# Packed small products in place of block-diagonal ones, and biases of the last layer added by TensorE

## What was changed

In the first two layers `k_bd` and `v_bd` become plain `k` and `v`; ScalarE alone copies out the keys, and the scores and the attention products are issued for each head and board on their own rows and columns, over banks rearranged to suit. The first layer's low half of the normalized rows is split one step later in VectorE's order. In the third layer `a_bd` becomes `a`, and the products with `wh` are issued in quarters of 64x64; its projection is cut into units of 512 and 256 columns, and the product that follows in two halves with a signal each. In the last layer TensorE adds two bias rows (high and low part) at the start of the two row projections, ScalarE copies out the mapped rows and half of `v`, GpSimd makes the last addition, and ScalarE's second exponential follows the queries and keys. In all layers SyncE issues the load of the layer norm's rows a step earlier.

```diff
-def run_steps(eng, step, groups, lag):
+def run_steps(eng, step, groups, lag, ahead=0):
...
-    body = (groups - head) // 2 * 2
+    body = (groups - head - ahead) // 2 * 2
...
@@ first two layers: operands, keys, scores, attention
-        k_bd = sb("k_bd", [P, 2, KC, NB, HPC, S], F32, MOVED)
-        v_bd = sb("v_bd", [P, 2, PAIRS, 2, HH, 2, VW], F32, HELD if direct else MOVED)
+        k = sb("k", [P, 2, KC, TOK], F32, MOVED)
+        v = sb("v", [P, 2, PAIRS, 2, HPC, VW], F32, HELD if direct else MOVED)
...
-        B_Q, B_K, B_V, B_PROJ = 1, 2, 1, 3
-        B_S, B_O = 4, 6
+        B_Q, B_K, B_V, B_PROJ = 1, 0 if direct else 2, 1, 3
+        B_S, B_O = 2 if direct else 4, 6
...
-                gn = ln.group(g)
-                if g.reg is None and g.c == EarlyLoads.FIRST:
+                gn = ln.group(g.back(-1))
+                if g.reg is None and g.c == EarlyLoads.FIRST - 1:
...
+                if direct and c2.exists(groups):
+                    exponential(0)
+                if b1.exists(groups):
+                    after(act, k_in_psum, b1)
+                    evacuate_T(k, B_K, 1).then_inc(k_ready.sem, 1)
+                if direct and c2.exists(groups):
+                    exponential(1)
...
-                    for hp in range(HPC // 2, HPC):
-                        r0 = hp * HD
-                        src = ps[r0:r0 + HD, B_K, :].rearrange("p (c b t) -> p c b t", c=KC, b=NB)
-                        dst = k_bd[r0:r0 + HD, b1.slot, :, :, hp, :]
-                        for c in range(KC):
...
-                                    last = nc.tensor.matmul(
-                                        ps[b * S:(b + 1) * S, B_S + t, col:col + HPC * S],
-                                        q[:, u, c, pb * S:(pb + 1) * S], k_bd[:, u, c, pb],
-                                        start=False, stop=True, skip_group_check=True)
+                    for hp in range(HPC):
+                        mask_bank(hp)
+                    for p in range(PAIRS):
+                        for c in range(KC):
+                            col = (p * KC + c) * S
+                            for b in range(2):
+                                toks = slice((2 * p + b) * S, (2 * p + b + 1) * S)
+                                for hp in range(HPC):
+                                    r = slice(hp * HD, (hp + 1) * HD)
+                                    last = nc.tensor.matmul(ps[b * S:(b + 1) * S, B_S + hp, col:col + S],
+                                                            q[r, u, c, toks], k[r, u, c, toks],
+                                                            start=False, stop=True, skip_group_check=True)
...
+                                        r = slice(c * S, (c + 1) * S)
+                                        last = nc.tensor.matmul(
+                                            ps[b * S:(b + 1) * S, B_O + c, col:col + VW],
+                                            probT[r, u, 0, hp * PAIRS + p, b * S:(b + 1) * S],
+                                            v[r, u, p, b, hp], start=True, stop=True, skip_group_check=True)
@@ third layer
-    THIRDS = ((0, 320), (320, 384), (704, WC - 704))
+    UNITS = ((0, 0, 512), (1, 0, 512), (0, 512, 256), (0, 768, WC - 768), (1, 512, 256), (1, 768, WC - 768))
...
-                            last = nc.tensor.matmul(ps[:, B_HP[h], col:col + P],
-                                                    wh[:, p, h * D + c * P:h * D + (c + 1) * P],
-                                                    a_bd[:, p, h].rearrange("q b t -> q (b t)"), start=True, stop=True)
+                                for half in range(2):
+                                    f0 = h * D + c * P + half * S
+                                    for b in range(2):
+                                        r = slice(b * S, (b + 1) * S)
+                                        last[b] = nc.tensor.matmul(ps[half * S:(half + 1) * S, B_HP[b], col:col + S],
+                                                                   wh[r, p, f0:f0 + S], a[r, p, h], start=True, stop=True)
@@ last layer: TensorE's projection of rows
-            def project(i, g, bank):
+            def project(i, g, bank, bias=None):
+                if bias is not None:
+                    nc.tensor.matmul(ps[:, bank, :], two_ones[:], bias_rows[:, bias].unsqueeze(1).to_broadcast([P, PAIRS, D]),
+                                     start=True, stop=False, skip_group_check=True)
@@ last layer: ScalarE
+                if b1.exists(groups):
+                    after(act, m_in_psum, b1)
+                    after(act, n_ready, b1.back(2))
+                    nc.scalar.activation(m[:, b1.slot].rearrange("q h e -> q (h e)"), ps[:, B_M, :],
+                                         ACT.Copy).then_inc(m_ready.sem, 1)
...
-                    exponentials(1)
                 if b1.exists(groups):
                     after(act, q_in_psum, b1)
                     after(act, scores_in_psum, b1.back(2))
                     with_bias(q, B_Q, 0).then_inc(q_ready.sem, 1)
                     after(act, k_in_psum, b1)
                     with_bias(k, B_K, 1).then_inc(k_ready.sem, 1)
+                if c2.exists(groups):
+                    exponentials(1)
...
+                    for c in range(KC):
+                        last = nc.scalar.activation(v[c * S:(c + 1) * S, b1.slot, :, 0, :, 0:HD], heads_of_sem(0, c), ACT.Copy)
@@ last layer: VectorE
-                    nc.vector.tensor_tensor(m[:, b1.slot].rearrange("q (p h) e -> q p (h e)", p=PAIRS),
-                                            ps[:, B_M, :].rearrange("q (p n) -> q p n", p=PAIRS),
-                                            m_bias[:].unsqueeze(1).to_broadcast([P, PAIRS, D]), ALU.add).then_inc(m_ready.sem, 1)
...
-                    nc.vector.scalar_tensor_tensor(out=y[:, e.slot], in0=t[:, e.slot], scalar=0.0, in1=x_res[:, e.slot],
-                                                   op0=ALU.max, op1=ALU.add).then_inc(y_ready.sem, 1)
...
+                    for c in range(KC):
+                        last = nc.vector.tensor_copy(v[c * S:(c + 1) * S, u, :, 1, :, 0:HD], heads_of_sem(1, c))
@@ last layer: GpSimd
+                    nc.gpsimd.tensor_tensor(y[:, e.slot], t[:, e.slot], x_res[:, e.slot], ALU.add).then_inc(y_ready.sem, 1)
```

More of the change, by code:

```diff
@@ L570, in _ @@
                     split_weight(n)
-            core.wait_constants(act)
-            act.wait_ge(made.sem, MADE)
+            act.wait_ge(core.constants_ready.sem, 1)
+            if not direct:
+                act.wait_ge(made.sem, 1)
             def step(g):
@@ L601, in evacuate_v, with evacuate_T @@
                     after(act, oT_in_psum if direct else o_in_psum, b1.back(2))
-                    for par in range(2):
-                        src = ps[0:S, B_V, :].rearrange("q (p j a e) -> q p j a e", p=PAIRS, j=HH, a=2)[:, :, :, par, :]
-                        last = nc.scalar.activation(v_bd[par * S:(par + 1) * S, b1.slot, :, 0, :, par, 0:HD], src, ACT.Copy)
+                    for c in range(KC):
+                        last = nc.scalar.activation(v[c * S:(c + 1) * S, b1.slot, :, 0, :, 0:HD], heads_of_v(0, c), ACT.Copy)
                     last.then_inc(v_act_ready.sem, 1)
-                if c2.exists(groups):
+                def evacuate_T(dst, bank, n):
+                    if bq is None:
+                        return nc.scalar.activation(dst[:, b1.slot], ps[:, bank, :].rearrange("p (c t) -> p c t", c=KC), ACT.Copy)
+                    for c in range(KC):
+                        last = nc.scalar.activation(dst[:, b1.slot, c], ps[:, bank, c * TOK:(c + 1) * TOK],
+                                                    ACT.Identity, bias=b_col[:, n, c:c + 1], scale=1.0)
+                    return last
+                if not direct and c2.exists(groups):
                     exponential(0)
@@ L611, in step @@
                     after(act, scores_in_psum, b1.back(2))
-                    if bq is not None:
-                        for c in range(KC):
[L614 to L621, removed]
+                    evacuate_T(q, B_Q, 0).then_inc(q_ready.sem, 1)
+                if direct and c2.exists(groups):
+                    exponential(0)
                 if b1.exists(groups):
                     after(act, k_in_psum, b1)
-                    for hp in range(HPC // 2):
-                        r0 = hp * HD
[L627 to L635, removed]
+                    evacuate_T(k, B_K, 1).then_inc(k_ready.sem, 1)
+                if direct and c2.exists(groups):
+                    exponential(1)
                 if gn is not None:
@@ L676, in _ @@
                     rest_of_weight(n)
-            core.wait_constants(dve)
-            dve.wait_ge(made.sem, MADE)
+            dve.wait_ge(core.constants_ready.sem, 1)
+            if not direct:
+                dve.wait_ge(made.sem, 1)
             def step(g):
@@ L708, in step @@
                 if direct:
```

(90 more changed lines are left out.)

395 lines of the change are left out of this document (197 added, 198 removed).

## What the kernel has to compute

```python
h = relu(layernorm(x)); x = x + L0(h, adj)   # 8-head attention: 6 static masks, 2 heads masked by adj | eye
h = relu(layernorm(x)); x = x + L1(h, adj)   # 4-head attention, all heads masked by adj
h = relu(layernorm(x)); x = x + L2(h, adj)   # graph attention, 4 heads of 256
h = relu(layernorm(x)); x = x + L3(h, adj)   # gated graph layer, 8 heads of 32

# L0 and L1, per board and head
attn = softmax(where(mask, q @ k.T * scale, -1e9)); out = concat(attn @ v) @ Wo + bo
# L2, per board and head
Wh = h @ W.T + bW; A = tanh(where(adj, (Wh @ attn) @ Wh.T, 0)); hp = relu(A @ Wh)
ha = concat(hp) @ A_w.T; hf = h @ fc_w.T; c = sigmoid(hf @ g1.T + ha @ g2.T + gbias); out = hf * c + ha * (1 - c)
# L3, per board and head; sm = adj
m = h @ map_w.T + map_b; n = m / norm(m per head); keep = ~sm[..., 0]
p = softmax(where(sm, -1e10, q @ k.T / sqrt(32))) * keep     # q and k are made from m
A = ((n @ n.T * ~sm) > 0.1) * p
sem = h @ gmap_w.T + gmap_b
out = relu((A @ sem) @ gcn_W.T / (A.sum(-1) + 1))
```

## Where the time went without the edit

| what | value |
|---|---|
| time, median of three | 2075.4 us |
| profiled execution | 2077.76 us, span 2075.8 us |
| busy PE, DVE, ACT, POOL | 1953.7, 1450.1, 897.8, 600.1 us |
| mean granted TensorE clock | 0.985 |
| first layer: static and adjacency masks into PSUM | 23.5 + 16.4 us busy in 32 groups |
| second layer: scores, attention product | 35.0 us, 37.2 us busy in 32 groups |
| last layer: attention product, 64x64 tiles | 2048 records, 37.6 us busy |
| last layer: mask into PSUM | 256 records, 20.1 us busy |

### One profiled run, no edit

One profiled execution on the slowest core, in us unless ns is written; L12 is line 12 of the kernel. 1 busy time (PEld: TensorE's weight loads), 2 busy tenths in 40 slices (PEclk: granted clock), 3 DMA queues, 4 the chain that ended last, 5 costly groups with the idle time before them and its releaser, 6 DMA issues. The chain is left out here.

```text
span 2075.8 us, 61017 instructions
## 1 busy us (share of the span) xinstructions
PE 1953.7 (94%) x22672; PEld 1834.2 (88%) x22672; DVE 1450.1 (70%) x3183; ACT 897.8 (43%) x1866; POOL 600.1 (29%) x685
## 2 busy tenths in 40 slices
PE   7999999799999889999999999999999798888887
PEld 7888888799999789999999999999999788888886
DVE  6889998577777545555555555555555389999998
ACT  6777777555555422222322232232222244444443
POOL 4555555322222011111011111111111154544443
PEclk9999999999999999999999999999999899999998
DMA  3222222343232201110011110011111012222221
GB/s 100 77 77 62 77 70 69 113 122 93 77 93 81 81 22 32 32 32 21 26 31 31 31 31 29 18 31 31 31 31 31 26 43 61 63 61 62 66 62 58
DMA packets 149378, 113.43 MB, mean 55 GB/s; under 512 B 42945, under 2 KB 148801, under 8 KB 149313
## 3 DMA queue, kind: packets, MB, share of 16 engines
q1 hardware_dynamic: 149312, 112.52, 18.8%
HBM read 78.93 MB, written 33.55 MB: 54 GB/s over the span
## 5 line engine op out<-in xcount | busy, mean ns | idle before, releaser
L275 POOL TENSOR_TENSOR ln_rstd<-ln_var_eps,minus_half 128x2 f32<-128x2 f32 x128 | 90.8, 709 | 798.1 <-DVE ln_var_eps L268 796.9
L1705 ACT ACTIVATE l_cat_hi<-banks 128x512 fp32r<-128x512 f32 x128 | 76.5, 598 | 260.1 <-PE banks L1876 260.1
L182 PE MATMUL banks<-ln_hT_hi,square_w_hi_held 128*128 128x256 f32 x512 | 151.7, 296 | 3.2 <-DVE square_w_lo_held L658 3.2
L292 ACT ACTIVATE ln_h<-ln_x,ln_shift,ln_rstd 128x256 f32<-128x256 f32 x256 | 139.7, 597 | 31.2 <-DVE ln_shift L282 26.7
L182 PE MATMUL banks<-ln_hT_hi,l_g_w_hi 128*128 128x256 f32 x512 | 148.8, 291 | 4.1 <-PEq L1974 4.1
L182 PE MATMUL banks<-l_cat_hi,l_aw_hi 128*128 128x256 f32 x512 | 144.5, 282 | 0.0
L183 PE MATMUL banks<-ln_hT_lo,square_w_hi_held 128*128 128x256 f32 x512 | 143.0, 279 | 0.0
L184 PE MATMUL banks<-ln_hT_hi,square_w_lo_held 128*128 128x256 f32 x512 | 142.6, 279 | 0.0
L184 PE MATMUL banks<-ln_hT_hi,l_g_w_lo 128*128 128x256 f32 x512 | 142.5, 278 | 0.0
L183 PE MATMUL banks<-ln_hT_lo,l_g_w_hi 128*128 128x256 f32 x512 | 142.5, 278 | 0.0
L183 PE MATMUL banks<-l_cat_lo,l_aw_hi 128*128 128x256 f32 x512 | 141.7, 277 | 0.0
(11 more groups left out here) (238 smaller groups left out, 6678.2 us busy)
## 6 DMA issues: line engine op xcount, KB each, us to landing
hidden<-y SPq DMA_DIRECT2D x96, 256.0 KB, 2.1
ln_x<-hidden SPq DMA_DIRECT2D x96, 256.0 KB, 2.8
x_res<-hidden SPq DMA_DIRECT2D x96, 256.0 KB, 3.0
ln_x<-x SPq DMA_DIRECT2D x32, 256.0 KB, 2.9
x_res<-x SPq DMA_DIRECT2D x32, 256.0 KB, 3.1
out<-y SPq DMA_DIRECT2D x32, 256.0 KB, 2.2
l_adj_u<-adj SPq DMA_DIRECT2D x96, 16.0 KB, 2.4
l_stage_attnT<-L_attnT SPq DMA_DIRECT2D x4, 256.0 KB, 3.6
```

Source lines behind the costliest of these rows:

```text
L182: nc.tensor.matmul(out, lhs(lh), rhs(rh), start=start, stop=False, skip_group_check=True)
L275: self.nc.gpsimd.tensor_tensor(self.rstd[:, g.slot], self.var_eps[:, g.slot], self.core.minus_half[:, 0:PAIRS], ALU.pow).then_inc(self.rst ...
L292: last = self.nc.scalar.activation(self.h[:, u, p, :], self.x[:, u, p, :], ACT.Relu, bias=self.shift[:, u, p:p + 1], scale=self.rstd[:, u, ...
L1705: nc.scalar.activation(cat_hi[:, h * KC:(h + 1) * KC], halves(B_HP[h]), ACT.Relu).then_inc(cat_hi_ready.sem, 1)
```

## A guess before measuring

TensorE was taken to bound the first three layers and VectorE the last; 45 + 39 + 51 + 24 = 159 us saved gives 1916 us, put at 1922 for new waits, range 1890 to 1962.

## Timing with the edit

The edit saved 5.5% of the run time.

The changed kernel takes 1962.82 us (1960.4 to 1963.13) against 2076.19 us for the kernel before on the same chip, a ratio of 0.9453 with a 95% interval of 0.9437 to 0.947: 5.5% or 113 us faster, and 41 us slower than forecast.

What follows compares the result with a forecast made beforehand.

Steps and rivals of the forecast that it cites:

- What bounds each layer: TensorE sets the pace in three of four layers; VectorE is fuller in the last, 157.26 of 170 us.
- The second layer: forecast 39 us: Second layer: scores 1.09 to 0.48 and attention 1.16 to 0.53 us, 1.2 us a step, 39 us.
- The third layer: forecast 51 us: Third layer: product 3.97 to about 2.0 us a group; with narrower projections and waits, 1.6 us a step, 51 us.
- The first layer: forecast 45 us: First layer: scores 2.17 to about 0.9, mask 1.25 to about 0.8 us; about 1.4 us a step, 45 us.
- The last layer: forecast 26 us less 2 us: Last layer: VectorE gives up 2.2 us of 12.8; 0.8 us a step returns, 26 us, less 2 preparing bias rows.
- The other side: First three layers: 64-row packed products do not overlap, adding some 9 us a step, about 2340 us; slower 0.02.

## Looking back

### Why the prediction was right and wrong

The kernel became 113 us faster. The main cause is TensorE's shorter stream of small per-board products in the second and third layers. These layers gained 60 us, and with 128-row products of the former sizes put back on TensorE alone in the first three layers, all else kept, these two returned 57.8 us (14.3 and 43.5). By the timelines the products themselves are about 46 us of it, all of the second layer's 14 and 32 of the third's 46. The second cause is the last layer, 28 us, where work was taken off VectorE: with all of it put back, the kernel lost 22 us again, 18 of them in this layer. The first layer gave 28 us. By the timelines the stretch with its small products makes 0.4 us a step of it, 10 to 13 us; most of the rest is waits of TensorE that went away, and no run brought those back alone.

- *What bounds each layer.* Right for the third (TensorE busy 298.39 of 300 us before, 300 of 300 after) and for the last (VectorE the fuller engine before, TensorE after). It did not hold fully for the first, whose 96% busy share (182.57 of 190 us) I took for a stream without waits. There TensorE stood after the first weighted tile, as the timeline of the kernel before shows (start, duration, group, idle before it and its releaser):

```profile
207.15 0.66 PE L887 MATMUL banks<-constants_sb,l_weighted 128*128 128x128 f32 x4
208.15 0.66 PE L887 MATMUL banks<-constants_sb,l_weighted 128*128 128x128 f32 x4 [0.34 <-POOL l_weighted L521]
208.65 0.60 PE L300 MATMUL banks<-constants_sb,ln_h 128*128 128x128 f32 x4
209.25 1.15 PE L943 MATMUL banks<-l_probT,l_v_bd 128*64 128x64 f32 x32
210.20 0.36 PE L836 MATMUL banks<-static_mask,ident_bf 128*64 128x384 bf16 x2
...
210.42 1.08 PE L854 MATMUL banks<-l_k_bd,l_q 128*64 128x256 f32 x8
211.28 0.38 PE L836 MATMUL banks<-static_mask,ident_bf 128*64 128x384 bf16 x2
...
211.50 1.08 PE L854 MATMUL banks<-l_k_bd,l_q 128*64 128x256 f32 x8
212.52 0.38 PE L182 MATMUL banks<-ln_hT_hi,l_w_hi_held 128*128 128x256 f32 x1
```

From the first transpose to the attention product are 2.10 us; after, with the layer norm's transposes between the two weighted tiles, 1.53 us. That shorter wait was in no term of the forecast.

- *The second layer: forecast 39 us, measured 14.0.* The step that failed is the size of the term, scores from 1.09 to 0.48 us and attention from 1.16 to 0.53 us: I subtracted a packed pace without its ends from busy times that include them. A group's busy time can end after the next group has begun (here by 0.22 us for the attention product, which ends at 552.94 us, and by 0.06 us for the scores). Starts against starts tell it. Before:

```profile
551.78 1.16 PE L931 MATMUL banks<-l_v_bd,l_probT 128*64 128x130 f32 x16
552.72 0.44 PE L846 MATMUL banks<-l_mask,ident_bf 128*64 128x256 bf16 x4
552.94 1.09 PE L854 MATMUL banks<-l_k_bd,l_q 128*64 128x128 f32 x16
553.97 0.39 PE L182 MATMUL banks<-ln_hT_hi,square_w_hi_held 128*128 128x256 f32 x1
```

and after:

```profile
530.22 0.70 PE L927 MATMUL banks<-l_v,l_probT 64*64 64x65 f32 x32
530.85 0.41 PE L810 MATMUL banks<-l_mask,ident_bf 128*64 128x256 bf16 x4
531.19 0.69 PE L843 MATMUL banks<-l_k,l_q 64*64 64x64 f32 x32
531.90 0.36 PE L179 MATMUL banks<-ln_hT_hi,square_w_hi_held 128*128 128x256 f32 x1
```

From attention to projections 553.97 - 551.78 = 2.19 us become 531.90 - 530.22 = 1.68 us, 0.5 us a step and not 1.2 (as a mean of the steady steps, 2.19 us become 1.75 us). The two products took 0.94 + 1.03 = 1.97 us before, not 2.25, and 0.63 + 0.71 = 1.34 us after, not 1.01. Besides, the mask takes 0.34 us to the next group where it took 0.22: it has 128-row tiles between groups of 64-row tiles, and this change of tile seems to cost some 0.1 us. The Trainium skill, "TensorEngine Tiling (Array Packing)", section Key Properties, says that a change of tiling mode drains TensorE; the trace agrees with those 0.12 us.

- *The third layer: forecast 51 us, measured 46.2.* The size is near by luck: the term of the product failed by almost half, and a gain elsewhere made up for part of it. I put the product at 3.97 us a group going to 2.0. From the start of the last projection ahead of it to the group behind it are 1.82 us before (1209.91 to 1211.73) and 1.30 us after, twice a step: 1.04 us saved in place of 2.0. Another 0.3 us lie behind the following product: from its start to the gate's products took 7.22 us before and 6.92 us after. TensorE had stood just before the gate's products, which start 0.42 us after the group ahead of them where 0.11 us is the usual distance, and I had not counted it. That product was cut in halves, which is a likely reason; no run put this back alone. These two give 41 of the 46 us. The timeline before:

```profile
1209.91 0.28 PE L184 MATMUL banks<-ln_hT_hi,l_g_w_lo 128*128 128x256 f32 x1
1210.03 1.95 PE L1876 MATMUL banks<-l_a_bd,l_wh 128*128 128x128 f32 x16
1211.73 0.39 PE L182 MATMUL banks<-l_wh_w_hi,ln_hT_hi 128*128 128x320 f32 x1
...
1226.38 0.28 PE L184 MATMUL banks<-ln_hT_hi,l_sq_lo 128*128 128x256 f32 x1
1226.80 0.36 PE L182 MATMUL banks<-l_hf_hi,l_sq_hi 128*128 128x256 f32 x1
```

and after:

```profile
1220.55 0.28 PE L181 MATMUL banks<-ln_hT_hi,l_g_w_lo 128*128 128x256 f32 x1
1220.76 1.16 PE L1948 MATMUL banks<-l_a,l_wh 64*64 64x64 f32 x64
1221.85 0.38 PE L179 MATMUL banks<-l_wh_w_hi,ln_hT_hi 128*128 128x256 f32 x1
```

- *The first layer: forecast 45 us, measured 27.6.* The forecast was scores 1.3 us and masks 0.45 us a step shorter, less some waits. The scores fell by 1.04 us by starts, from 1.88 us (0.86 and 1.02 in the timeline above) to 0.84. Two steps failed. The attention product was put at nothing, and it went up: 0.95 us before, and 1.43 us after for two halves, the second of which waits for ScalarE's copy. And the masks, forecast to fall from 1.25 to 0.8 us, went up as well: by starts from 0.44 us (0.22 twice) to 0.56 us:

```profile
216.76 0.65 PE L942 MATMUL banks<-l_probT,l_v 64*32 64x64 f32 x32
217.60 0.65 PE L942 MATMUL banks<-l_probT,l_v 64*32 64x64 f32 x32 [0.20 <-ACT l_probT L634]
218.19 0.41 PE L815 MATMUL banks<-static_mask,ident_bf 128*64 128x256 bf16 x4
...
218.75 0.91 PE L843 MATMUL banks<-l_k,l_q 32*64 32x64 f32 x64
219.59 0.38 PE L179 MATMUL banks<-ln_hT_hi,l_w_hi_held 128*128 128x256 f32 x1
```

In these two steps the stretch from the attention product to the projections takes 3.27 us before and 2.83 us after. As a mean of the steady steps (100 to 340 us before, 100 to 320 us after) it takes 3.43 and 3.02 us, while the whole step goes from 11.31 to 10.21 us. So the small products and their masks make 0.4 of 1.1 us. Another 0.46 us went from the transposes ahead of them (2.00 to 1.54 us), where the wait above stood, and 0.23 us from the stretch of projections (5.90 to 5.67 us).

- *The last layer: forecast 26 us less 2 us, measured 27.9 us and 4 us.* Right in that only part of VectorE's 2.2 us returns: the step went from 12.8 to 11.9 us, where TensorE is 97% busy. The size is near in part by luck, since the offloads, to which I gave all of it, account for 18 us of the 27.9. The other 10 us stayed when all the offloads were taken back; of the steady steps of the kernel before, those in which VectorE waited for loaded rows and three with a stretch at a granted clock of one half, 1.2 GHz, are 6.2 us longer than the steps of that run, where both are gone; no run separates the two. With the mapped rows alone put back on VectorE the layer took 4.7 us more, and the kernel 1968.82 us. From the third layer's last `th` to this layer's first `prob` it is 44.6 us now and was 40.5 us, where I had allowed 2 us for the bias rows. How much of the 4 us is theirs is open: the mean granted clock of that stretch was 0.83 before and is 0.73 now, and with the mapped rows alone put back, and the bias rows still prepared, it took 41.8 us at a clock of 0.80.

- *The other side.* Packed products that do not overlap were named as the way to a slower kernel. They overlapped, at 18 ns a record in 64x64 tiles. With the third layer's product in tiles of 64 rows by 128 columns the fear came true, 63 ns a record, and the layer took 877.6 us where it took 871.2 with zeros in its operands. The sum for this case was off: 9 us a step in 32 steps would have given 2363 us, not 2340.

- *The range.* 1890 to 1962 us missed 1962.82 us by a hair, all of it on the side of too large a gain; the sizes of the first two layers, 42 us too much together, are the miss.

### What to carry to other kernels

Price a change to an engine's stream by the time from one group's start to the next group's start, on both sides, and add the cost of each change of tile shape; busy times hold an end that the next group hides. Price every group that the edit touches, also those that are expected to stay as they are. Block-diagonal zeros are worth removing where TensorE has no idle time and the small tiles split the columns. When several operations leave a full engine, expect the gain to stop where the next engine is full: the last of them may be worth almost nothing.

### What the runs showed of the hardware

In the third layer, products on two row halves with all 128 columns did not overlap, though they used different rows and different banks: 63 ns a record of 64 columns, where a record of 128 columns on the whole array took 124 ns. With 64x64 tiles it was 18 ns, so with the columns split the row halves did overlap. The Trainium skill, "TensorEngine Tiling (Array Packing)", section Key Properties, says that different tiles can load weights and multiply in parallel; for these two tiles, with operands of 64 columns in float32, the run shows otherwise, and the measurement decides.

Tiles of 128 rows by 64 columns overlapped when neighbours wrote different column halves: the first layer's attention product took 37.1 us so and 62.5 us when neighbours wrote the same half.

The same projections did not always run at one pace. In the third layer the 24 products of the gate took 2.72 us in the changed kernel (1236.05 to 1238.77) and 2.82 us with wide products (1222.36 to 1225.18), at a granted clock of 1.00 in both. An earlier group of 48 products in the same steps took 5.55 and 5.73 us; in the kernel before they took 5.55 us, as in the changed one. Such differences make up most of what the 43.5 us that the wide products cost there are more than the product itself, which explains 1.04 us a step or 32 us. No run says why.

A small addition of VectorE seems to have been held up by GpSimd. `den`, which adds two SBUF tiles of 16 columns, takes 515 ns in the changed kernel,

```profile
L1379 DVE TENSOR_TENSOR l_den<-l_kept,l_z 128x16 f32<-128x16 f32 x25 | 12.9, 515 | 0.8
```

where it took 175 ns before. The timeline of VectorE has it here:

```profile
1700.19 0.60 DVE L1379 TENSOR_TENSOR l_den<-l_kept,l_z 128x16 f32<-128x16 f32 x1
...
1712.22 0.43 DVE L1379 TENSOR_TENSOR l_den<-l_kept,l_z 128x16 f32<-128x16 f32 x1
```

and that of GpSimd has a long product here:

```profile
1711.59 1.04 POOL L1218 TENSOR_TENSOR l_m_sq<-l_m 128x512 f32<-128x512 f32 x1
```

Both end at 1712.63 to 1712.65 us; the entry of the step before ends with its GpSimd product as well (1700.79 and 1700.77). With the mapped rows back on VectorE the two no longer coincide, and `den` takes 175 ns. So it looks as if VectorE's addition of two SBUF tiles could not finish while GpSimd's ran; the runs show the coincidence, and none tested it by itself.

The Trainium skill, "SBUF — State Buffer", section "SBUF: two separate sides", says that an operation of VectorE with two SBUF inputs and one of GpSimd that reads SBUF take a shared pair of ports in turn, each for its whole instruction. The trace agrees with that, by the two ends at 1712.65 and 1712.63 us.
